# Channel attention block: three banks for scores and for chunks, sums of three key tiles, seven weight slots

**Trace summary.** How to read it: one execution, slowest core, us unless ns; L and a number is a source line. 1 busy time by engine, 2 the same in 40 slices (tenths; PEclk the granted TensorE clock), 3 DMA queues, 4 the chain that set the end, 5 groups by cost and what they waited for, 6 DMA issues and landing times.

```text
span 9271.1 us, 238737 instructions
## 1 busy us (share of the span) xinstructions
PE 8051.0 (87%) x105962; PEld 3962.6 (43%) x105962; DVE 5567.3 (60%) x9800; ACT 4800.4 (52%) x6549; POOL 3962.9 (43%) x2198
## 2 busy tenths in 40 slices
PE   5898988989888897988979889798897988979889
PEld 3344443434434344443444434444344443444434
DVE  3756747567475674756747566575665756657465
ACT  4454554545545455454554545545455454554545
POOL 1452534525345253452624426244262543625436
PEclk9898998989989899998999989889898998989989
DMA  0000000000000000000000000000000000000000
GB/s 12 8 9 8 2 15 2 9 8 2 15 2 9 8 2 15 2 9 8 2 15 2 9 8 2 15 2 9 8 2 15 2 9 8 2 15 2 9 1 9
DMA packets 14533, 67.65 MB, mean 7 GB/s; under 512 B 8672, under 2 KB 9408, under 8 KB 9408
## 3 DMA queue, kind: packets, MB, share of 16 engines
q1 hardware_dynamic: 13504, 52.37, 1.5%
HBM read 26.67 MB, written 25.69 MB: 6 GB/s over the span
## 4 chain that ended last, share of the span: by engine, by line
PE 66%; DVE 19%; ACT 8%; issue 4%; POOL 3%; SPq 1%; DMA 0%; POOLq 0%; DVEq 0%; ACTq 0%
PE ps L827 20%; PE ps L796 11%; PE ps L816 9%; DVE nm L1144 6%; PE ps L838 5%; DVE nmax L964 2%; PE ps L730 2%; PE ps L724 2%; PE ps L611 2%; DVE ex L973 2%; DVE inv L1194 2%; PE ps L616 2%; PE ps L762 2%; PE ps L632 1%; PE ps L659 1%
## 5 line engine op out<-in xcount | busy, mean ns | idle before, releaser
L1144 DVE TENSOR_REDUCE nm<-ps 128x1 f32<-128x448 f32 x5600 | 3356.5, 622 | 1384.6 <-PE ps L796 1367.0
L386 POOL TENSOR_TENSOR psum<-p 128x896 f32<-128x896 f32 x1344 | 2841.6, 2114 | 2354.5 <-ACT p L570 2354.5
L570 ACT ACTIVATE p<-ps 128x896 f32<-128x896 f32 (+1 forms) x2800 | 2566.0, 917 | 2272.1 <-PE ps L816 2269.4
L827 PE MATMUL ps<-p,vt 128*32 128x448 f32 x22400 | 2723.3, 543 | 7.1 <-ACT acc L577 6.7
L796 PE MATMUL ps<-kst,qst 96*32 96x448 bf16 x21952 | 2207.6, 374 | 237.2 <-DVE nm L1144 195.8
L816 PE MATMUL ps<-qst,kst 99*32 99x448 bf16 x21952 | 1701.2, 356 | 13.2 <-ACT qst L560 13.2
L796 PEld LDWEIGHTS ps<-kst,qst 96*32 96x32 bf16 x21952 | 635.6, 95 | 1537.3 <-DVE nm L1144 896.7
L816 PEld LDWEIGHTS ps<-qst,kst 99*32 99x32 bf16 x21952 | 694.2, 97 | 623.1 <-issue 347.6
L827 PEld LDWEIGHTS ps<-p,vt 128*32 128x32 f32 x22400 | 724.0, 111 | 421.7 <-ACT p L570 88.1
L349 POOL TENSOR_TENSOR ex<-ex,rden 128x784 f32<-128x784 f32 x256 | 414.0, 1639 | 1005.0 <-DVE rden L986 1005.0
L838 PE MATMUL ps<-psum,ones 128*32 128x224 f32 x10752 | 806.5, 353 | 36.6 <-POOL psum L391 36.6
(11 more groups left out here) (187 smaller groups left out, 8342.0 us busy)
## 6 DMA issues: line engine op xcount, KB each, us to landing
x<-in_x SPq DMA_DIRECT2D x16, 1568.0 KB, 6.5
out<-y SPq DMA_DIRECT2D x16, 1568.0 KB, 5.1
vec<-in_qkv_b SPq DMA_DIRECT2D x24, 0.1 KB, 1.5
sel<-in_sel SPq DMA_DIRECT2D x1, 144.0 KB, 2.5
spread<-in_spread SPq DMA_DIRECT2D x1, 128.0 KB, 2.5
wproj<-in_proj_w SPq DMA_DIRECT2D x8, 4.0 KB, 1.6
wfc<-in_fc_w SPq DMA_DIRECT2D x3, 32.0 KB, 2.1
wqk<-in_WqT SPq DMA_DIRECT2D x6, 2.0 KB, 1.9
```

The source lines that it names most:

```text
L386: nc.gpsimd.tensor_tensor(psum2[:, kk % RS, :, :], p[:, 2 * kk % RING, :, :], p[:, (2 * kk + 1) % RING, :, :], ALU.add).then_inc(s_p2s, 1)
L570: nc.scalar.activation(p[0:m, t % RING, :, :], ps[0:m, bank(b, t):bank(b, t) + 2, 0:BQ], ACT.Exp).then_inc(s_p, 1)
L827: last = mm(ps[r:r + 32, 4, 0:BQ], vt[:, t, r:r + 32], p[:, t % RING, r // C, :], start=t == 0, stop=t == TILES - 1)
L1144: v.tensor_reduce(nm2[0:m, g, i, e:e + 1], ps[0:m, 6 + n % 2, 0:EC], X_AXIS, ALU.max).then_inc(s_m, 1)
```

**Old kernel.**

| what | value |
|---|---|
| median of three runs | 9260.2 us (9241.69 to 9281.26) |
| the profiled execution | 9272.93 us, span 9271.1 us |
| TensorE matmul busy | 8051.0 us, 87% |
| VectorE, ScalarE, GpSimd busy | 60%, 52%, 43% |
| mean granted TensorE clock | 0.927 of full speed |
| maximum of a chunk on VectorE | 622 ns, x5600 |
| addition on GpSimd, 128x896 | 2114 ns, x1344 |
| exponential of a tile, both images, 128x896 | 917 ns, x2800 |
| a ScalarE copy of 128x448 out of PSUM | 542 ns |
| chain that ended last, by engine | PE 66%, DVE 19%, ACT 8%, issue 4%, POOL 3% |

**Reference program.**

```python
def _L3_conv_ref(x, Wq, Wk, Wv):
    B, Cc, H, W = x.shape                       # 32, 64, 56, 56
    N = H * W                                   # 3136
    xf = x.reshape(B, Cc, N)
    q = jnp.einsum('oc,bcn->bno', Wq, xf)       # 8 channels
    k = jnp.einsum('oc,bcn->bon', Wk, xf)
    v = jnp.einsum('oc,bcn->bon', Wv, xf)
    energy = jnp.einsum('bno,bom->bnm', q, k)
    attn = jax.nn.softmax(energy, axis=-1)
    out = jnp.einsum('bcm,bnm->bcn', v, attn)
    return out.reshape(B, Cc, H, W) + x
```

**Change tried.** The scores of a tile no longer go to a pair of banks but image by image to three banks in turn (0, 1, 2), with one exponential per image in place of one for both. The chunks and shift rows have three banks in turn (3, 6, 7), but for the first groups, which keep 6 and 7, and the chunks are dealt over all 25 steps in place of 23. GpSimd sums three key tiles instead of two, by two additions for each three tiles, so that 17 additions per block take the place of 13, and 8 denominator groups the place of 12. The ring `p` has seven slots in place of five, and the shift rows are made one step later.

```diff
--- before.py
+++ after.py
@@ -64,17 +64,18 @@
 BLOCKS = N // BQ
 QD = BQ // 2
 STEPS = 23
-RING = 5
-SUMS = TILES // 2
+RING = 7
+SUMS = TILES // 3
+ADDS = 2 * SUMS + 1
 RS = 3
 VG = 4
 VGN = -(-TILES // VG)
 assert VGN == ECN
 BOXES = 3
 AHEAD = 2
-DONE, SHIFTS = 19, 20
-SLOTS = TILES - 2
-DENS = {5: 0, 6: 1} | {2 * k + 3: k for k in range(2, SUMS - 1)}
+DONE, SHIFTS = 19, 21
+SCORE_BANKS, CHUNK_BANKS = (0, 1, 2), (3, 6, 7)
+DENS = {5: 0} | {3 * k + 4: k for k in range(1, SUMS - 1)}
 LAST_DEN, INVERT, SPREAD = 1, 1, 3
 
 
@@ -111,7 +112,7 @@
 
 def slot(b, t):
 
-    return b * SLOTS + t - (2 if t > SHIFTS else 0)
+    return b * TILES + t
 
 
 def dealt(at):
@@ -125,16 +126,48 @@
 
 def chunks(b, t):
 
-    return [] if DONE <= t <= SHIFTS else list(range(dealt(slot(b, t)), dealt(slot(b, t) + 1)))
-
-
-RESUMED = {n for b in range(BLOCKS - 2) for n in (dealt(slot(b, SHIFTS + 1)), dealt(slot(b, SHIFTS + 1)) + 1)}
+    return list(range(dealt(slot(b, t)), dealt(slot(b, t) + 1)))
+
+
+def first_pass():
+
+    for n in range(CH0):
+        yield "chunk", n
+    for i in range(2):
+        yield "shift", i
+    for b in range(BLOCKS - 1):
+        for t in range(TILES):
+            for n in chunks(b, t):
+                yield "chunk", n
+            if t == SHIFTS:
+                for i in range(2):
+                    yield "shift", 2 * b + 2 + i
+
+
+ITEMS = list(first_pass())
+BANK_OF = {item: 6 + place % 2 if place < CH0 + 2 else CHUNK_BANKS[place % 3] for place, item in enumerate(ITEMS)}
+LAST_IN = {item: next((e for e in reversed(ITEMS[:place]) if BANK_OF[e] == BANK_OF[item]), None) for place, item in enumerate(ITEMS)}
 assert all(dealt(slot(b, DONE)) >= needed(b + 1) for b in range(BLOCKS - 1))
 
 
-def bank(b, t):
-
-    return 2 * ((b * TILES + t) % 2)
+def chunk_bank(kind, n):
+
+    return BANK_OF[kind, n]
+
+
+def slot_of(b, t):
+
+    return (b * TILES + t) % RING
+
+
+def summed(t):
+
+    return ADDS if t == TILES - 1 else t // 3 * 2 + max(t % 3, 1)
+
+
+def score_bank(b, t, i):
+
+    return SCORE_BANKS[(2 * (b * TILES + t) + i) % 3]
 
 
 def half_strip(pair, strip, half):
@@ -229,7 +262,7 @@
         nm2, nm, nr = sb("nm2", [128, TILES, 2, ECN]), sb("nm", [128, TILES, 2]), sb("nr", [128, 2, TILES, 2])
         nmp = sb("nmp", [128, TILES, 2, PARTS], BF16)
         p = sb("p", [128, RING, 2, BQ])
-        psum2 = sb("psum2", [128, RS, 2, BQ])
+        psum3 = sb("psum3", [128, RS, 2, BQ])
         ones32, spread = sb("ones32", [128, 32]), sb("spread", [128, 2, 128])
         acc, rs, inv = sb("acc", [128, BQ]), sb("rs", [128, BQ]), sb("inv", [128, QD])
 
@@ -254,7 +287,7 @@
         s_e, s_m, s_nmp, s_nrow, s_shift = map(sem, ("energy", "energy_max", "max_parts", "shift_mm", "shift"))
         s_np = sem("max_step")
         s_et, s_p, s_av, s_acc, s_rs, s_on, s_res3 = map(sem, ("energy_t", "p", "av", "sums_out", "inverse", "out_normal", "residual3"))
-        s_p2s, s_dn, s_sp = map(sem, ("p_pair_sums", "denominator_mm", "inverse_spread"))
+        s_p3s, s_dn, s_sp = map(sem, ("p_sums", "denominator_mm", "inverse_spread"))
 
         block = es.enter_context(nc.Block())
 
@@ -379,16 +412,19 @@
 
                 for b in range(BLOCKS):
                     t0, k0 = (pr * BLOCKS + b) * TILES, (pr * BLOCKS + b) * SUMS
-                    u0 = (pr * BLOCKS + b) * (SUMS + 1)
+                    u0 = (pr * BLOCKS + b) * ADDS
                     for kk in range(SUMS):
-                        pool.wait_ge(s_p, t0 + 2 * kk + 2)
+                        sums = psum3[:, kk % RS, :, :]
+                        pool.wait_ge(s_p, 2 * (t0 + 3 * kk + 2))
                         pool.wait_ge(s_dn, k0 + kk - RS + 1) if b > 0 or kk >= RS else pool.wait_ge(s_dn, k0)
-                        nc.gpsimd.tensor_tensor(psum2[:, kk % RS, :, :], p[:, 2 * kk % RING, :, :], p[:, (2 * kk + 1) % RING, :, :],
-                                                ALU.add).then_inc(s_p2s, 1)
-                    pool.wait_ge(s_p, t0 + TILES)
-                    pool.wait_ge(s_p2s, u0 + SUMS)
-                    tail = psum2[0:LAST, (SUMS - 1) % RS, :, :]
-                    nc.gpsimd.tensor_tensor(tail, tail, p[0:LAST, (TILES - 1) % RING, :, :], ALU.add).then_inc(s_p2s, 1)
+                        nc.gpsimd.tensor_tensor(sums, p[:, slot_of(b, 3 * kk), :, :], p[:, slot_of(b, 3 * kk + 1), :, :], ALU.add).then_inc(s_p3s, 1)
+                        pool.wait_ge(s_p, 2 * (t0 + 3 * kk + 3))
+                        pool.wait_ge(s_p3s, u0 + 2 * kk + 1)
+                        nc.gpsimd.tensor_tensor(sums, sums, p[:, slot_of(b, 3 * kk + 2), :, :], ALU.add).then_inc(s_p3s, 1)
+                    pool.wait_ge(s_p, 2 * (t0 + TILES))
+                    pool.wait_ge(s_p3s, u0 + 2 * SUMS)
+                    tail = psum3[0:LAST, (SUMS - 1) % RS, :, :]
+                    nc.gpsimd.tensor_tensor(tail, tail, p[0:LAST, slot_of(b, TILES - 1), :, :], ALU.add).then_inc(s_p3s, 1)
 
 
         @block.scalar
@@ -557,17 +593,19 @@
                     for i in range(2):
                         act.wait_ge(s_nrow, n1 * 2 + i + 1)
                         q0, q1 = first_tiles(b)[0] * MT, min(ENDS[b] * MT, N)
-                        nc.scalar.activation(qst[KP:KA, i, q0:q1], ps[KP:KA, 6 + i, 0:q1 - q0], ACT.Copy).then_inc(s_shift, 1)
+                        nc.scalar.activation(qst[KP:KA, i, q0:q1], ps[KP:KA, chunk_bank("shift", 2 * b + i), 0:q1 - q0],
+                                             ACT.Copy).then_inc(s_shift, 1)
 
                 def weights(b, t):
 
                     n1, m = (pr * BLOCKS + b) * TILES + t, tile_rows(t)
-                    act.wait_ge(s_et, n1 + 1)
                     if b > 0 or t >= RING:
                         act.wait_ge(s_av, n1 - RING + 1)
                         b1, t1 = divmod(b * TILES + t - RING, TILES)
-                        act.wait_ge(s_p2s, (pr * BLOCKS + b1) * (SUMS + 1) + t1 // 2 + 1)
-                    nc.scalar.activation(p[0:m, t % RING, :, :], ps[0:m, bank(b, t):bank(b, t) + 2, 0:BQ], ACT.Exp).then_inc(s_p, 1)
+                        act.wait_ge(s_p3s, (pr * BLOCKS + b1) * ADDS + summed(t1))
+                    for i in range(2):
+                        act.wait_ge(s_et, 2 * n1 + i + 1)
+                        nc.scalar.activation(p[0:m, slot_of(b, t), i, :], ps[0:m, score_bank(b, t, i), 0:BQ], ACT.Exp).then_inc(s_p, 1)
 
                 def sums_out(b):
 
@@ -782,18 +820,23 @@
                             last = mm(ps[0:KP, 2 + 2 * i + j, 0:EC], sel[:, i, j, :], parts[:, c % 3, :], start=True, stop=True)
                     last.then_inc(s_sq2, 1)
 
+                def free_bank(kind, n):
+
+                    if LAST_IN[kind, n] is None:
+                        pe.wait_ge(s_shift, pr * BLOCKS * 2)
+                        return
+                    before, m = LAST_IN[kind, n]
+                    if before == "chunk":
+                        pe.wait_ge(s_m, pr * CH + m + 1)
+                    else:
+                        pe.wait_ge(s_shift, pr * BLOCKS * 2 + m + 1)
+
                 def score_chunk(n):
 
                     g, e, i = CHUNKS[n]
-                    if n in RESUMED:
-                        b = next(b for b in range(BLOCKS) if n < dealt(slot(b + 1, 0)))
-                        pe.wait_ge(s_shift, (pr * BLOCKS + b + 2) * 2)
-                    elif n >= 2:
-                        pe.wait_ge(s_m, pr * CH + n - 1)
-                    else:
-                        pe.wait_ge(s_shift, pr * BLOCKS * 2)
+                    free_bank("chunk", n)
                     for r in range(0, tile_rows(g), 32):
-                        last = mm(ps[r:r + 32, 6 + n % 2, 0:EC], qst[0:KP, i, g * MT + r:g * MT + r + 32], kst[0:KP, i, e * EC:e * EC + EC],
+                        last = mm(ps[r:r + 32, chunk_bank("chunk", n), 0:EC], qst[0:KP, i, g * MT + r:g * MT + r + 32], kst[0:KP, i, e * EC:e * EC + EC],
                                   start=True, stop=True)
                     last.then_inc(s_e, 1)
 
@@ -802,40 +845,42 @@
                     n1 = pr * BLOCKS + b
                     pe.wait_ge(s_nmp, n1 + 1)
                     for i in range(2):
+                        free_bank("shift", 2 * b + i)
                         for j, g in enumerate(first_tiles(b)):
                             m = tile_rows(g)
-                            last = mm(ps[KP:KA, 6 + i, j * MT:j * MT + m], nmp[:, g, i, :], ident16[:, 0:m], start=True, stop=True)
+                            last = mm(ps[KP:KA, chunk_bank("shift", 2 * b + i), j * MT:j * MT + m], nmp[:, g, i, :], ident16[:, 0:m], start=True, stop=True)
                         last.then_inc(s_nrow, 1)
 
                 def scores3(b, t):
 
-                    if b > 0 or t >= 2:
-                        pe.wait_ge(s_p, (pr * BLOCKS + b) * TILES + t - 1)
                     for i in range(2):
+                        m = 2 * (b * TILES + t) + i
+                        if m >= 3:
```

(19 more changed lines are left out.)

**After the run.** The edit saved 1.4% of the run time.

The kernel after takes 9140.7 us (median of four runs, 9131.0 to 9152.9) against 9270.7 us for the kernel before in the same comparison: a ratio of 0.9863, 95% interval 0.9833 to 0.9894. The forecast was 9114 us, with a range of 9040 to 9210.

A forecast was written before the change was run, and what follows sets the result against it. TensorE was taken to set the pace in the second pass, busy 48.54 of 50 us, with GpSimd setting the last block's end; 170 + 64 - 24 - 64 = 146 us off 9260 gave 9114 us, range 9040 to 9210.

The forecast's parts named there:

- Holes closed by the third bank: Score chunks on TensorE: a third chunk bank returns about a third of 195.8 us waiting for VectorE's maxima, 64 us.
- Denominators: TensorE in the second pass: four fewer denominator groups per block, 448 in all at 0.38 us each, save 170 us.
- Waits at the maxima chain: TensorE: chunks going on during the maxima chain and shift rows make new waits, 1.5 us per pair, 24 us lost.
- The additions did fit into a block: GpSimd in all blocks but the last: 36 us of additions fit into some 41 us.
- The last block: No chunks there; GpSimd's 17 additions, about 37 us, set its end: 4 us lost per pair, 64 us in all.
- The strongest way to the other side: GpSimd late, denominators wait in every block, ring holds ScalarE: 2 us in 112 blocks, about 9340 us; slower given 0.07.
- Two exponentials for one: ScalarE: 0.92 us for both images becomes an estimated 1.1 us for two, under a 1.37 us step, off the path.

**Why the total was right and most of its terms were not.**

The measured 9140.7 us lies in the forecast range, and the direction was right. The forecast summed four terms: 170 us saved by fewer denominator groups, 64 us by holes closed by the third chunk bank, less 24 us for new waits at the maxima chain (VectorE's last steps on a block's maxima: a reduction, three short casts and two subtractions), less 64 us in the last block. Two of these were mis-sized by a factor of over two, in opposite directions, and the first came out smaller than forecast. That the total landed in the range is luck: the stage that the change touches, the second pass, gained 93 us in the profiled executions, not 146, and 49 us more came from a part that the change does not touch.

- **The main cause of the measured gain is the third chunk bank**, not the sums of three tiles. With sums of two tiles and the new banks the second pass of all pairs took 4912 us against 5108 before; the same kernel with the chunks in two banks took 5068. That makes 156 us for the third bank, where I had put 64. It was measured with sums of two tiles; with sums of three the third bank was not taken away by itself. With sums of three tiles on the old banks the kernel took 9452.8 us, 2.1% more than before.
- **Holes closed by the third bank, 4 us per pair: mis-sized.** I took the waits that the matmul rows name (195.8 us, 12 us per pair) and guessed that a third would go. Only 91 us of them lie in the 16 second passes, and with three banks and sums of two tiles 8 us of these are left, so nearly all went. The gain in time was larger still: in one pair TensorE's idle time went from 12.0 to 5.3 us with the third bank, and the pass of that pair from 317.4 to 307.2 us. A likely reason is that the modelled ends of the matmuls cover the first part of each hole: four chunk matmuls stand in the trace with 0.36 us, but the next group starts 0.19 us after them (5050.13 to 5050.32 in the kernel after). The weight loads of the chunks name waits for the maxima of 898.7 us with two banks and of 538.5 us with three, which fits a loss larger than the matmul rows show.
- **Denominators, 0.38 us for each of 448 groups: too large.** In one pair TensorE was busy 301.9 us with sums of two tiles and the new banks, and 294.0 us with sums of three: 7.9 us for 28 groups, 0.28 us each. The time of the pass went the other way, from 307.2 to 312.9 us in those pairs, and by 103 us over all pairs (4912 to 5015). The four more additions per block (GpSimd busy 249.5 us in the pass against 191.0) do this in two ways that are priced below, 159 us at the chain and 42 us in the last block (34.21 to 36.85 us). By difference (159 + 42 - 103) the groups themselves gave an estimated 98 us where I had 170. With the additions kept off the maxima chain the sums of three tiles took 4856 us, 56 us less than sums of two without that wait; sums of two tiles with the same wait were not run, and sums of two with the chunks paused during the chain took 4872.
- **Waits at the maxima chain, 1.5 us per pair.** This is the step that failed worst: it cost 159 us in all, 10 us per pair, where the forecast had 24 us in all. I had counted the missing pause, and not what GpSimd does to VectorE. The short casts to bf16 that begin inside an addition last until it has ended: 0.18 us when GpSimd is idle, 1.2 and 2.0 us in one chain of the kernel after. With 17 additions of 2.1 us in a block of 44.5 us, GpSimd was in one at the first and at the second cast of each of the 96 chains inside a second pass; with 13 it was so at the first cast alone. The additions did fit into a block, as forecast; when they ran was what cost. The chain grew from 1.6 to 4.0 us, and TensorE stood idle for it 1.4 to 1.7 us in each of blocks 1 to 4 and 2.7 us in block 5. With the additions of tiles 18 to 20 made to wait until the chain was over, and nothing else changed, the kernel took 9003.7 us, and the second pass 4856 in place of 5015 us. The Trainium skill, SBUF — State Buffer, section "Who interferes with whom", says of a cast in a two-port mode and of an instruction with two SBUF inputs that they take ports that GpSimd shares, and that this is an exclusive lock: the one that comes second "fully blocks". The trace agrees, as far as the lengths go (which mode a cast ran in is in no row): the first casts of 96 of 112 chains began inside an addition and each ended 0.03 to 0.04 us behind it; the subtraction with two SBUF inputs, begun inside one 16 times, took 1.98 us in place of 0.17; the reduction with one input stayed at 0.20 us inside additions.
- **The last block, 64 us.** This one was right: GpSimd's additions set its end, and it grew from 34.66 to 36.85 us, 2.2 us where I had 2.5, besides the 1.5 us credited too much. The strongest way to the other side, denominators that wait for GpSimd in every block, did not come: TensorE waits for it in the last block alone, 4.7 us per pair in place of 2.3.
- **Two exponentials for one, off the path.** Right: ScalarE was busy 0.98 us for the two of them (2734.2 us over 2800 tiles) where the joint one took 0.92. The matmuls of the numerators name a wait for it of only 3.1 us in the whole execution.
- **What the forecast did not have at all:** the part of a pair ahead of the second pass, whose instructions are the same, took 3845 us in the profiled execution before and 3796 in that after. It runs at a mean granted clock of 0.80 or of 0.88 in most pairs, 247 or 236 us long, and after had fewer pairs at the lower one. Without that, the 142 us between the two profiled spans are 93 us. These 93 us are the sum of what was measured: 156 and 40 us gained with the third bank and with what came along, 103 us lost with the sums of three tiles.

What remains open: which of the three score banks, the split exponential, the seven slots and the later shift rows bring the other 40 us (with three banks and sums of two tiles, putting the pause back gained 40 us more, and with two banks the pause was not run); how much the third bank is worth under sums of three tiles; and what decides how often the first part of a pair gets the lower clock.

**What to carry to other kernels.**

Where one engine fills banks for another that is away now and then (VectorE in a chain of small steps, or in a reciprocal of 1.55 us), count the banks against its longest absence: here a third bank brought 156 us, more than the matmuls that were removed. (More than three were not tried.) Before work goes to GpSimd, look at what VectorE does at that time, since casts and operations with two inputs in SBUF waited here for the running addition, and each link of a chain can meet another one; one wait on GpSimd's side took that back. Judge a change inside a stage by that stage's length, since in the profiled executions a third of the total's gain (49 of 142 us) came from another stage, where the granted clock differed.

**What was not expected of the hardware.**

- A cast of 128 partitions x 6 or 8 elements takes 0.18 us alone and 1.98 to 2.03 us when it begins just behind an addition of 2.1 us on GpSimd. VectorE counts as busy all that time (215.0 against 200.2 us in a pair's pass), so the busy share hides the wait.
- The same 1924 matmuls ahead of the second pass take 236 us at a mean granted clock of 0.88, or 247 us at 0.80, within one execution of one kernel.
- Holes of about 2 us at the shift rows of each block came with a lower clock: in the second passes of the two kernels that had them (sums of three tiles on the old banks, and sums of three on the new banks with the pause put back) TensorE was at half clock (1.2 in place of 2.4 GHz) for 331 and 319 us, in the others for 119 to 159 us. Between the first and the last block the clock fell 47 and 50 times in these two, each time within 2.5 us behind the end of such a hole, though not behind each hole; before the change it did not fall there, and in the kernel after, with holes of 1.6 to 2.7 us at the chain, it did once.
